# Graph attention with residual norm on eight cores: another order of loads and of work in the opening

## The diff under test

The loads of the vectors and of `adj` are issued ahead of the load of the second half of the first x. On VectorE the weight chain (`adj_parts`, `product_low_part`) stands ahead of the query splits and around the low part of x's second half; on TensorE the projection of the first map is cut in two, with the weight products between the halves, and the first half of map 0's values is computed ahead of the first scores, into the second score buffer (`values_home`). The products of zeros are 7, 2 and 2 instead of 7 and 6. In the 16 slots the projections, value halves, copies, roundings and products of probabilities and values are mostly moved one or two slots earlier.

```diff
--- before.py
+++ after.py
@@ -210,6 +210,10 @@
             return queries[:, b % 2, side, :]
+        def values_home(b, half):
+            return score_ps[:, 1, :] if (b, half) == (0, 0) else turn_ps[:, :]
         def out_groups(b):
             return LAST_GROUPS if b == LAST else OUT_GROUPS
@@ -228,7 +232,7 @@
         START_SLOTS = 2 * NB
-        WARM = (7, 6)
+        WARM = (7, 2, 2)
         block = ctx.enter_context(nc.Block())
@@ -289,9 +293,9 @@
             sp.dma_start(x_sb[:, 0, HALVES[0]], x[0][:, HALVES[0]]).then_inc(first_half_loaded, 16)
             sp.dma_start(wq_sb[:, :], wq_rep).then_inc(wq_loaded, 16)
-            sp.dma_start(x_sb[:, 0, HALVES[1]], x[0][:, HALVES[1]]).then_inc(x_loaded[0], 16)
             sp.dma_start(vec[:, :], vectors).then_inc(vec_loaded, 16)
             sp.dma_start(adj_sb[:, :], adj).then_inc(adj_loaded, 16)
+            sp.dma_start(x_sb[:, 0, HALVES[1]], x[0][:, HALVES[1]]).then_inc(x_loaded[0], 16)
             for b in range(1, XSLOTS):
                 sp.dma_start(x_sb[:, b, :], x[b]).then_inc(x_loaded[b], 16)
             for b in range(LAST):
@@ -386,7 +390,7 @@
                     add_bias(0, 1)
                 if k == 4:
                     add_bias(1, 0)
-                if k == 6:
+                if k == 5:
                     split_x(2)
                 if k == 7:
                     add_bias(1, 1)
@@ -432,18 +436,17 @@
                     act.wait_ge(x_loaded[b % XSLOTS], 16 * (b // XSLOTS + 1))
                 act.copy(x_hi[:, b % 2, cols], x_sb[:, b % XSLOTS, cols]).then_inc(x_hi_done, inc)
-            def round_q(b):
+            def round_q(b, half, side):
                 cuts, inc = parts_of(b)
-                for h, cols in enumerate(cuts):
-                    act.wait_ge(q_done, 2 * b + inc * (h + 1))
-                    act.copy(queries[:, b % 2, 0, cols], turn_ps[0:REP, cols]).then_inc(q_rounded, inc)
-                    act.copy(queries[:, b % 2, 1, cols], turn_ps[0:REP, cols]).then_inc(q_rounded, inc)
+                cols = cuts[half]
+                act.wait_ge(q_done, 2 * b + inc * (half + 1))
+                act.copy(queries[:, b % 2, side, cols], turn_ps[0:REP, cols]).then_inc(q_rounded, inc)
             def copy_vt(b, half):
                 act.wait_ge(vt_done, copies_to(b, 4 * half + 4))
                 act.copy(vt[:, b, half * 4:half * 4 + 4, 0:2 * C],
-                         turn_ps[:, :].rearrange("p (n w) -> p n w", n=4)).then_inc(vt_copied, 1)
+                         values_home(b, half).rearrange("p (n w) -> p n w", n=4)).then_inc(vt_copied, 1)
             def copy_pair(b, i):
@@ -504,35 +507,39 @@
             round_x(0, 0)
             act.wait_ge(wq_loaded, 16)
             act.copy(wq_hi[:, :], wq_sb[:, :]).then_inc(wq_hi_done, 1)
-            round_x(0, 1)
-            round_q(0)
+            round_q(0, 0, 0)
             act.wait_ge(const_mm, 1)
             act.copy(w_hi[:, C:2 * C], att_ps[:, 0, 0:C]).then_inc(w_hi_done, 1)
-            round_x(1)
+            round_x(0, 1)
+            round_q(0, 0, 1)
             act.wait_ge(const_mm, 3)
             act.copy(w_hi[:, 0:C], att_ps[:, 1, 0:C]).then_inc(w_hi_done, 1)
             act.copy(value_bias[:, :], att_ps[:, 1, C:2 * C]).then_inc(w_hi_done, 1)
+            round_q(0, 1, 0)
+            round_q(0, 1, 1)
+            copy_vt(0, 0)
+            round_x(1)
             act.copy(w_hi[:, 2 * C:WW], wq_sb[:, 0:D]).then_inc(wq_parts_done, 1)
             for t in range(START_SLOTS):
                 if t == 15:
                     copy_pair(PROJECTED, 0)
                 exponent(t // NB, t % NB)
                 if t == 1:
-                    copy_vt(0, 0)
-                if t == 3:
                     copy_vt(0, 1)
+                if t == 2:
+                    round_q(1, 0, 0)
+                    round_q(1, 0, 1)
                 if t == 4:
-                    round_q(1)
-                if t == 5:
                     round_x(2)
-                if t == 7:
+                if t == 6:
                     copy_vt(1, 0)
-                if t == 10:
+                if t == 8:
                     copy_vt(1, 1)
+                if t == 9:
+                    round_x(3)
                 if t == 11:
-                    round_x(3)
-                if t == 12:
-                    round_q(2)
+                    round_q(2, 0, 0)
+                    round_q(2, 0, 1)
             act.wait_ge(bn_chain, 7)
             for s in range(1, LAST):
@@ -705,7 +712,6 @@
             split_first_x(0)
             dve.wait_ge(wq_hi_done, 1)
             dve.tensor_tensor(wq_lo[:, :], wq_sb[:, :], wq_hi[:, :].bitcast(F32), ALU.subtract).then_inc(wq_lo_done, 1)
-            split_first_x(1)
             dve.wait_ge(vec_loaded, 16)
             dve.tensor_scalar(bn_veps[:, :], vec[:, VAR:VAR + 1], EPS_BN, None, ALU.add).then_inc(bn_chain, 1)
             dve.tensor_tensor(bn_diff[:, :], vec[:, BT:BT + 1], vec[:, MEAN:MEAN + 1],
@@ -719,40 +725,40 @@
             dve.wait_ge(bn_chain, 5)
             dve.tensor_scalar(adj_scaled[:, :], adj_sb[:, :], bn_scale[:, 0:1], None, ALU.mult).then_inc(made_const, 1)
             dve.tensor_tensor(bn_part[:, :], bn_diff[:, :], bn_scale[:, :], ALU.mult).then_inc(bn_chain, 1)
+            adj_parts()
+            split_first_x(1)
+            product_low_part()
             split_q(0, 0, 0)
             split_q(0, 1, 0)
             split_q(0, 1, 1)
-            adj_parts()
             split_q(0, 0, 1)
             for t in range(START_SLOTS):
                 row_max(t // NB, t % NB)
-                if t == 0:
-                    product_low_part()
                 if t == 1:
                     first_recip(0)
                 if t == 2:
                     first_recip(1)
+                if t == 4:
+                    first_recip(2)
+                    split_q(1, 0)
+                    split_q(1, 1)
                 if t == 5:
-                    first_recip(2)
+                    first_recip(3)
                     norm_shift()
                     query_weight_low_part()
                 if t == 6:
-                    first_recip(3)
                     first_recip(4)
-                    split_q(1, 0)
-                    split_q(1, 1)
+                if t == 7:
+                    first_recip(5)
                 if t == 8:
-                    first_recip(5)
+                    first_recip(6)
                 if t == 9:
-                    first_recip(6)
-                if t == 10:
                     first_recip(7)
+                if t == 11:
+                    combine(0, 0)
                 if t == 12:
-                    combine(0, 0)
+                    row_recip(1, 0)
                 if t == 13:
-                    row_recip(1, 0)
-                if t == 14:
                     split_q(2, 0)
                     split_q(2, 1)
                     combine(0, 1)
@@ -817,17 +823,17 @@
                     done = pe.matmul(o, wq_hi[:, :], x_lo[:, b % 2, cols], start=False, stop=True)
                 done.then_inc(q_done, 2)
-            def project_first():
+            def project_first(h):
                 pe.wait_ge(wq_hi_done, 1)
-                for h, cols in enumerate(HALVES):
-                    o = turn_ps[0:REP, cols]
-                    pe.wait_ge(x_hi_done, h + 1)
-                    pe.matmul(o, wq_hi[:, :], x_hi[:, 0, cols], start=True, stop=False)
-                    pe.wait_ge(wq_lo_done, 1)
-                    pe.matmul(o, wq_lo[:, :], x_hi[:, 0, cols], start=False, stop=False)
-                    pe.wait_ge(first_x_lo_done, h + 1)
-                    pe.matmul(o, wq_hi[:, :], x_lo[:, 0, cols], start=False, stop=True).then_inc(q_done, 1)
+                cols = HALVES[h]
+                o = turn_ps[0:REP, cols]
+                pe.wait_ge(x_hi_done, h + 1)
+                pe.matmul(o, wq_hi[:, :], x_hi[:, 0, cols], start=True, stop=False)
+                pe.wait_ge(wq_lo_done, 1)
+                pe.matmul(o, wq_lo[:, :], x_hi[:, 0, cols], start=False, stop=False)
+                pe.wait_ge(first_x_lo_done, h + 1)
+                pe.matmul(o, wq_hi[:, :], x_lo[:, 0, cols], start=False, stop=True).then_inc(q_done, 1)
             def keep_warm(products):
@@ -843,6 +849,8 @@
                     pe.wait_ge(queries_loaded[b % 2], 16 * QUERY_READS * ((b - PROJECTED) // 2 + 1))
                 if k == 4 and b == 0:
                     pe.wait_ge(q_split, 4)
+                if k == 1 and b == 0:
+                    pe.wait_ge(vt_copied, 1)
                 if k >= 2 or b >= 1:
                     pe.wait_ge(exp_done, NB * b + k - 1)
@@ -854,15 +862,15 @@
             def values_and_adj(b, half):
-                if half == 0 and b < 2:
+                if (b, half) == (0, 0):
+                    pe.wait_ge(w_lo_done, 2)
+                elif (b, half) in ((0, 1), (1, 0)):
                     pe.wait_ge(q_split, 4 * b + 4)
-                    if b == 0:
```

(38 more changed lines are left out.)

## The computation

```python
x_q = einsum('dc,bcn->bnd', wq, x);  x_k = einsum('dc,bcn->bdn', wq, x)
attn = softmax(einsum('bnd,bdm->bnm', x_q, x_k), axis=-1)
attn = attn / (1e-9 + attn.sum(axis=1, keepdims=True))
x_r = einsum('bdn,bnm->bdm', einsum('dc,bcn->bdn', adj, x) + bv[None, :, None], attn)
t = einsum('dc,bcn->bdn', adj, x - x_r) + bt[None, :, None]
t = (t - bn_mean) * rsqrt(bn_var + 1e-5) * gamma + beta      # per channel
y = x + relu(t)
out = layernorm(x + y, axis=-1)
```

## The kernel as it stood

| quantity | before |
|---|---|
| time, median of 3 runs (lowest to highest) | 375.44 us (373.03 to 375.72) |
| time of the profiled execution | 373.53 us |
| span of its slowest core, first to last instruction | 371.8 us (page: 371.6) |
| spans of the 8 cores | 367.4 to 371.8 us |
| busy: TensorE, VectorE, ScalarE, GpSimd | 96%, 76%, 65%, 43% |
| share of TensorE in the chain that ended last | 86% |

### Profiler output for the unedited kernel

The page is one execution under the profiler, slowest core; times in us unless marked ns, Lnnn a source line. Parts: engine busy times, 40 slices in busy tenths (PEclk is TensorE's granted clock), DMA queues, the critical chain, the costliest instruction groups (busy, mean ns, idle before and its releaser), DMA issues.

```text
span 371.6 us, 8369 instructions; the slowest of 8 cores (367.4 to 371.8 us)
## 1 busy us (share of the span) xinstructions
PE 355.5 (96%) x2753; PEld 338.5 (91%) x2753; DVE 284.0 (76%) x567; ACT 240.3 (65%) x378; POOL 158.3 (43%) x141
## 2 busy tenths in 40 slices
PE   7799999997999999999999999999999999999991
PEld 6689898997999999999999999999999999999991
DVE  3776874695788788788877878788878878898755
ACT  5597866754857666675858566685766667475511
POOL 1335514545533445555343455543334555331442
PEclk9899999999999999999999999999999999999997
DMA  6300016146182645538184443718354562713112
GB/s 173 122 4 0 2 59 145 26 144 141 71 240 90 193 109 180 143 123 218 59 228 113 162 125 135 205 59 244 96 186 117 170 155 113 171 75 97 59 57 114
DMA packets 28555, 45.75 MB, mean 123 GB/s; under 512 B 3424, under 2 KB 20704, under 8 KB 28512
## 3 DMA queue, kind: packets, MB, share of 16 engines
q1 hardware_dynamic: 28368, 44.96, 41.6%
q10 hardware_dynamic: 144, 0.26, 0.2%
HBM read 26.07 MB, written 19.14 MB: 122 GB/s over the span
## 4 chain that ended last, share of the span: by engine, by line
PE 86%; DVE 4%; issue 4%; DMA 2%; ACT 2%; POOL 0%; POOLq 0%; DVEq 0%; SPq 0%; ACTq 0%
PE att_ps L893 55%; PE score_ps L851 15%; PE turn_ps L882 4%; PE turn_ps L884 4%; PE turn_ps L883 4%; DMA x_sb<-x 2%; DVE neg_max L602 1%; PE score_ps L836 1%; ACT probs L476 1%; PE turn_ps L866 1%; PE turn_ps L867 1%; PE turn_ps L868 1%; DVE y_sb L687 0%; DVE last_stats L702 0%; DVE queries L581 0%
## 5 line engine op out<-in xcount | busy, mean ns | idle before, releaser
L893 PEld LDWEIGHTS att_ps<-values,probs 128*128 128x128 f32 x2048 | 247.9, 191 | 10.9 <-issue 0.6
L893 PE MATMUL att_ps<-values,probs 128*128 128x129 f32 x2048 | 249.7, 274 | 0.2 <-POOL values L358 0.2
L476 ACT ACTIVATE probs<-score_ps,neg_max 128x1024 f32<-128x1024 f32 x128 | 142.6, 1114 | 94.7 <-DVE neg_max L602 94.3
L602 DVE TENSOR_REDUCE neg_max<-score_ps 128x1 f32<-128x1024 f32 x128 | 155.8, 1217 | 30.1 <-PE score_ps L851 28.6
L851 PE MATMUL score_ps<-queries 96*128 96x512 f32 x256 | 86.5, 420 | 4.1 <-ACT probs L476 2.3
L365 POOL TENSOR_TENSOR y_sb<-y_sb,x_sb 128x1024 f32<-128x1024 f32 x15 | 35.4, 2363 | 80.5 <-ACT y_sb L486 79.6
L335 POOL TENSOR_TENSOR x_lo<-x_sb,x_hi 128x1024 fp32r<-128x1024 f32 x15 | 35.4, 2360 | 68.9 <-ACT x_hi L433 63.1
L342 POOL TENSOR_TENSOR vt<-vt,value_bias 128x512 f32<-128x512 f32 x32 | 40.9, 1278 | 21.4 <-ACT vt L445 21.4
L851 PEld LDWEIGHTS score_ps<-queries 96*128 96x128 f32 x256 | 40.0, 191 | 5.7 <-issue 5.3
L655 DVE SCALAR_TENSOR_TENSOR pre<-att_ps,col_inv,vt 128x128 f32<-128x128 f32 x128 | 37.7, 345 | 6.4 <-DVE col_inv L646 2.9
L358 POOL TENSOR_TENSOR values<-vt,values 128x256 f32<-128x256 f32 (+1 forms) x45 | 33.6, 760 | 8.6 <-DVE values L636 8.6
(11 more groups left out here) (82 smaller groups left out, 209.6 us busy)
## 6 DMA issues: line engine op xcount, KB each, us to landing
x_sb<-x SPq DMA_DIRECT2D x15, 512.0 KB, 5.3
out<-y_sb SPq DMA_DIRECT2D x15, 512.0 KB, 2.6
shuffle<-squares SPq DMA_DIRECT2D x14, 512.0 KB, 3.4
shuffled<-shuffle SPq DMA_DIRECT2D x56, 128.0 KB, 3.6
q_stage<-q_shuffle SPq DMA_DIRECT2D x39, 128.0 KB, 3.6
queries<-q_shuffle SPq DMA_DIRECT2D x39, 128.0 KB, 3.8
q_shuffle<-q_parts SPq DMA_DIRECT2D x13, 256.0 KB, 3.2
x_sb<-x SPq DMA_DIRECT2D x2, 256.0 KB, 2.9
```

What stands on the lines that cost most here:

```text
L476: act.activation(to, score, ACT.Exp, bias=neg_max[:, p, k:k + 1], accum_out=row_sum[:, p, k:k + 1]).then_inc(exp_done, 1)
L602: dve.tensor_reduce(neg_max[:, b % 2, k:k + 1], score_ps[:, k % 2, :], AX.X, ALU.max, negate=True).then_inc(max_done, 1)
L893: done = pe.matmul(att_ps[:, (b * NO + g) % 2, at:at + VW], probs[:, b % 2, i, j * P:(j + 1) * P], values[:, b % 2, i, :], start=(i == 0 a ...
```

## Expected

TensorE was taken to bound the kernel (86% of the chain); a lead of about 3 us, less a wait of about 1.2 us, gave net about 1.8 us, from 375.44 to 373.7 us, range 371.4 to 375.9.

## On the chip

Slower: a run takes 1.2% more time than it did.

The changed kernel takes 379.72 us (median; 376.44 to 384.17) against 374.81 us for the kernel before in the same comparison. The ratio is 1.0115, with a 95% interval from 1.0088 to 1.0141: slower by about 4.3 us, where 1.7 us of gain were forecast. It leaves out the executions in which all cores of one die ran slower (2 of the 17 of the changed kernel), so it is a little less than the ratio of the medians.

The account below looks back on a forecast made before the run.

Parts of the forecast that it names:

- The step that failed: After the opening: later copies only move, TensorE's total work stays and it is full, so net about 1.8 us is kept.
- The check that was made: Slots, ahead of the fourth exponential: two 1.0 us roundings of map 1's queries make TensorE wait about 1.2 us.
- The lead at the fifth scores: Opening: fifth scores near 18.8 us instead of 20.42, map 1's projection (1.4 us) already done; about 3 us of TensorE work.
- The strongest counter-case: Opening: clock stays low through values and scores, doubling their 1.5 us; ScalarE's crowded slots eat the rest: 376.2 us.

## Afterwards

### Why the prediction was wrong

**The main cause.** Moving the pieces of slots 8 to 15 up by one or two slots put ScalarE's rounding of map 2's queries (1.92 us) ahead of one exponential, and VectorE's split of them (2.47 us) and a combination (1.3 us) ahead of a row maximum. The exponentials free the score buffers, so TensorE waited 1.00 and 2.39 us there, on all eight cores, and on three of them the clock then dropped to its lower level. With these late moves alone in the kernel before, the ratio was 1.0097 (1.0057 to 1.0137), against 1.0115 (1.0088 to 1.0141) for the whole change; with only the late lists of ScalarE and VectorE mended in the changed kernel it was 1.0018 (0.9979 to 1.0058), and what was left of these waits was 1.24 and 0.35 us.

**The step that failed** is that the later copies "are only moved, and TensorE's total work stays", and that the gain is "kept to the end, because after the opening TensorE is full". The total did stay (356.4 us; 356.0 before). But the prediction added up work and never asked, for each moved piece, what then stood behind it on its engine. TensorE was full before because each row maximum and exponential came in time; where an exponential was late, TensorE had 2.84 us of other products to do, two thirds of which the change moved a slot forward. A moved copy is free only if no exponential or row maximum that the next scores need comes later for it. The prediction did this check for the queries of map 1 and not for those of map 2, where the same pattern stood: a rounding ahead of an exponential, with a split to follow. From slot 8 to 16 the cores took 16.0 us before and 19.5 after: these are 3.4 of the 4.5 us by which the mean span grew in the profiled executions. Another 0.6 us went right behind, with the lower clock on three cores, and about 0.5 us ahead of slot 8.

**The check that was made came out near its size.** For the rounding of map 1's queries a wait of about 1.2 us was forecast; the slowest core has 1.45 us ahead of the scores at 23.13 us, and the eight cores have 0.5 to 1.5 us, 1.05 on the mean.

**The lead at the fifth scores was not there.** The first scores were to start about 0.5 us earlier; on the mean of the cores they start 1.4 us later (12.4 us; 11.0 before). For the fifth scores about 18.8 us was forecast instead of 20.42. The slowest core of the changed kernel has 19.71, but on the mean of the cores it is 20.0 after and 19.3 before; what was gained is only that the projection of map 1 (1.4 us) is then behind TensorE. One mistake was the core. The profile before shows the one on which x's second half was rounded at 7.30 us; the eight had 5.4 to 7.3 us, on the mean 5.9. The low clock at 8 to 10 us, too, was that of two cores of eight, and the 86% of the chain was read on yet another core: the slowest had 80%, the eight 80 to 90%, which still makes TensorE the engine that sets the time. On a usual core x's second half came too early for the weight chain to hide behind it. After the change it was rounded at 8.0 us on the mean, a slip of 2.1 us, not 0.4. Part of it is the load (7.2 us with only the two loads swapped); the rest is ScalarE's list, where it now stands behind the rounding of the transposed weight, without idle time before it. The first exponential came at 14.5 us on the mean (13.7 before), where 13.8 instead of 15.15 was forecast.

**What the new opening did as forecast.** The vectors came earlier, `w_lo` was complete at 10.2 us on the mean instead of 13.9 (near 9.5 was forecast), and the 1.5 us wait for it went. On the three cores whose clock stayed up there, the stretch from the first scores to slot 8 took 17.3 us, where it had taken 18.3 to 18.6 on six cores before: about 1 us gained. Together with the early slots this about paid for itself: with slots 8 to 15 put back, the mean of the cores' spans was 370.7 us, exactly that of before, the ratio 1.0039 (0.9989 to 1.0090). So nothing was gained by them, but the opening as such was not the loss. Opening and early slots belong together, though. With all slots put back and only loads and opening changed the ratio was 1.0105 (1.0039 to 1.0171): the first scores came 2.3 us later than before, and TensorE then ran dry near 17 us and went on at the lower clock, 0.7 us more. With only the two loads swapped the ratio was 1.0060 (1.0025 to 1.0094).

**The strongest counter-case named a part of the loss, and in the wrong place.** It put 376.2 us on a clock that stays low through the values and scores of the opening, with the rest eaten by ScalarE's crowded slots; the kernel took 379.72 us, and most of the loss is idle time of TensorE at the full clock. The granted clock was 1.00 from 8 to 16 us on the slowest core; it fell at 17.9 to 19.2 us on five cores, for 3.4 us each (before, two cores had such a drop at 12.9 and 13.8 us, and two at 8.0), and at 49 to 50 us on three, for 3.4 or 6.8 us. On those three the slot after the late wait took 5.2 to 6.8 us, on the others 4.0 to 4.1.

**What stays open.** The 0.5 us at slot 8 are 1.4 us of later first scores less 0.8 us of shorter slots 0 to 7. The lower clock took part of that gain back: on the five cores that had it these slots took 18.0 to 18.5 us, on the other three 17.3. Why it came on those five, and later on those three, no run tells. The time follows the slowest core, whose distance from the mean differs between the kernels (3.0 to 4.9 us in these comparisons); no run explains it. How much of the 3.4 us is the rounding, the split and the combination each is shown for the combination only: put back alone, it gave 1.3 us of the wait back.

### What to carry to other kernels

When a piece of work is moved forward in an engine's list, the price is not its duration but what it now stands ahead of: for each moved piece, name the next instruction on that engine that another engine waits for, and ask when that one could have run. Ask this most at the end of a moved region, where the filling work of the full engine has been used up and every wait shows whole. And look at all cores before taking a start time from a page: the slowest core of a profile can be the unusual one.

### What the runs showed of the hardware

TensorE's clock can fall while the engine still works part of the time. On the slowest core of the changed kernel TensorE was busy 1.95 of 2 us, then 1.00 of 2 us, then 0.60 of 2 us, and the granted clock went from 1.00 to 0.50, that is from 2.4 to 1.2 GHz, near 49 us; it came back near 56 us. Five other cores with the same 2.4 us wait kept 1.00, so the same program loses on some cores and not on others: the slot behind the wait took 5.2 to 6.8 us on the three, and 4.0 to 4.1 us on the five. The Trainium skill, TensorE: Matmul & The Clock Gate, Part 1: The HAM clock gate, says that the clock gate has a default, throttled state of 1.2 GHz, which activity releases, and a busy one of 2.4 GHz. The levels seen here agree: every profiled core of every run has 1.00 and 0.50 and nothing between.

Two small loads of 3 and 64 KB, issued ahead of a half map of 256 KB, went with a rounding of that half map 1.3 us later on the mean of the cores (5.9 to 7.2 us, by the profiles of two separate comparisons, so that part of it may be their difference). The issue order explains 0.94 us of it: with the two loads ahead of it the load was issued at 2.91 us, before at 1.97 us. The Trainium skill, DMA: Bandwidth & Descriptors, Issuing engines are not separate DMA queues, says that all transfers run on the same 16 DMA engines and interleave; that the rest is such sharing was not tried here.
